# Routed experts of a fused layer: gate and down weights requested separately, narrow tiles' activation queued ahead of the next split

**Trace summary.** One profiled execution on the slowest core, in us unless ns is written; L12 is line 12 of the kernel. 1 busy time (PEld: TensorE's weight loads), 2 busy tenths in 40 slices (PEclk: granted clock), 3 DMA queues, 4 the chain that ended last, 5 costly groups with the idle time before them and its releaser, 6 DMA issues.

```text
span 770.3 us, 17687 instructions
## 1 busy us (share of the span) xinstructions
PE 724.1 (94%) x7456; PEld 605.2 (79%) x7456; DVE 454.8 (59%) x760; ACT 342.8 (45%) x657; POOL 330.6 (43%) x351
## 2 busy tenths in 40 slices
PE   6989999999978999999899998998999899999995
PEld 4757888878857878888787987997898788888883
DVE  4836484574553545588924765556556525767755
ACT  4244453453445543331103666666766643232142
POOL 0354665566483733011020454565555334454332
PEclk9988999999999999999979999999999999999998
DMA  8020021122032133001310387888787875433222
GB/s 296 33 70 3 30 87 55 31 71 71 30 96 72 44 111 111 27 0 36 129 55 1 124 291 275 279 305 290 276 303 277 301 249 177 122 107 112 67 83 82
DMA packets 53119, 99.71 MB, mean 129 GB/s; under 512 B 5104, under 2 KB 13808, under 8 KB 53040
## 3 DMA queue, kind: packets, MB, share of 16 engines
q1 hardware_dynamic: 47360, 79.96, 30.2%
q0 software_dynamic: 5680, 18.62, 7.6%
HBM read 79.95 MB, written 18.61 MB: 128 GB/s over the span
## 4 chain that ended last, share of the span: by engine, by line
PE 66%; DVE 13%; ACT 9%; DMA 6%; issue 3%; POOL 3%; SPq 0%; POOLq 0%; ACTq 0%; DVEq 0%
PE bank L611 19%; PE bank L347 12%; PE bank L635 9%; PE bank L526 6%; DMA RAW<-in_wgu 4%; PE bank L450 4%; DVE GL L192 4%; PE bank L425 4%; PE bank L1026 3%; ACT GH L191 2%; POOL xl L184 2%; PE bank L558 2%; ACT xh L183 1%; PE bank L1074 1%; DVE sg L587 1%
## 5 line engine op out<-in xcount | busy, mean ns | idle before, releaser
L184 POOL TENSOR_TENSOR xl<-RAW,xh 128x1024 fp32r<-128x1024 f32 x31 | 74.9, 2415 | 137.2 <-ACT xh L183 111.6
L611 PE MATMUL bank<-XH,GH 128*128 128x512 f32 x256 | 103.4, 404 | 3.1 <-ACT sg L585 3.1
L191 ACT ACTIVATE ah<-sg 128x512 fp32r<-128x512 f32 (+1 forms) x64 | 33.6, 525 | 159.8 <-DVE sg L587 149.2
L611 PE MATMUL bank<-XL,GH 128*128 128x512 f32 x256 | 101.3, 396 | 0.0
L611 PE MATMUL bank<-XH,GL 128*128 128x512 f32 x256 | 101.1, 395 | 0.0
L192 DVE TENSOR_TENSOR GL<-RAW,GH 128x1024 fp32r<-128x1024 f32 (+1 forms) x66 | 79.7, 1243 | 30.7 <-ACT GH L191 27.9
L963 POOL DMA_INDIRECT xg<-x1d,idxu x39 | 50.6, 1297 | 70.6 <-DVE idxu L944 31.3
L436 DVE TENSOR_TENSOR r<-bank,vst 128x256 f32<-128x256 f32 x64 | 26.7, 423 | 91.5 <-PE bank L425 90.9
L1026 PE MATMUL bank<-RH,GH 128*128 128x256 f32 x256 | 74.6, 291 | 0.3 <-DVE GL L192 0.3
L191 ACT ACTIVATE GH<-RAW 128x1024 fp32r<-128x1024 f32 (+1 forms) x68 | 65.5, 1007 | 20.5 <-DMA RAW<-in_wgu 14.5
L1026 PE MATMUL bank<-RL,GH 128*128 128x256 f32 x256 | 73.2, 286 | 0.0
(11 more groups left out here) (208 smaller groups left out, 1762.2 us busy)
## 6 DMA issues: line engine op xcount, KB each, us to landing
RAW<-in_wgu SPq DMA_DIRECT2D x23, 1024.0 KB
RAW<-in_wd SPq DMA_DIRECT2D x23, 512.0 KB
yd<-RAW SPq DMA_DIRECT2D x39, 256.0 KB
RAW<-in_wsgu SPq DMA_DIRECT2D x14, 512.0 KB
x<-in_xtok SPq DMA_DIRECT2D x16, 256.0 KB, 3.9
x1d<-x SPq DMA_DIRECT2D x16, 256.0 KB, 2.0
RAW<-in_wsd SPq DMA_DIRECT2D x8, 512.0 KB
out_x<-x SPq DMA_DIRECT2D x16, 256.0 KB, 2.0
```

The lines of the kernel that those rows point to most:

```text
L184: b = PO.op(lambda e: e.tensor_tensor(DL[:, p, :, :], draw[:, rawp(w), :, :], DH[:, p, :, :].bitcast(F32), ALU.subtract), a, dloaded[w], *f)
L191: a = AC.op(lambda e: e.activation(hi, src, ACT.Copy), *tokens, *free)
L611: t = PE.op(lambda e, b=b, k=k, c=c, wt=wt, xx=xx, n=n: e.matmul(bank[b][:], wt[:, p, k, c:c + 128], xx[h][:, k, :], start=(n == 1), stop= ...
```

**Timings so far.**

| what | before |
|---|---|
| median of 3 runs | 773.38 us (772.12 to 778.37) |
| profiled execution, its span | 772.09 us, 770.3 us |
| mean granted TensorE clock | 0.971 |
| TensorE busy | 724.1 us (94%) |
| VectorE, ScalarE, GpSimd busy | 59%, 45%, 43% |
| routed tiles on TensorE | about 430 to 630 us |
| wide tile, matmuls of gate/up (L1026), down (L1074), transposes (L1001) | 5.61, 2.74 to 2.8, 0.87 us |
| narrow tile, gate/up (L1043), down (L1074), transposes (L1001, L1057) | 2.79, 1.40, 0.44, 0.44 us |
| granted clock in 470:490, 530:550, 590:610 | 0.91, 0.91, 0.92; 1.00 in the other windows of 20 us |
| TensorE idle in the ten windows from 430 to 630 | 11.5 us of 200 |

**Reference program.**

```python
x = _layernorm(x + attn(x))
probs = softmax(x @ w_gate); topk_w, topk_ids = top_k(probs, 2); topk_w /= topk_w.sum(-1)
combine = sum(topk_w[..., None] * one_hot(topk_ids, 8), 1)
gu  = einsum('th,ehf->etf', x, w_gate_up)        # w_gate_up: 8 x 512 x 512
act = silu(gu[..., :256]) * gu[..., 256:]
eo  = einsum('eti,eih->eth', act, w_down)        # w_down: 8 x 256 x 512
routed = einsum('te,eth->th', combine, eo)
shared = silu_and_mul(x @ w_sh_gate_up) @ w_sh_down
x = _layernorm(x + routed + shared)
```

**Patch.**

`load(w)` becomes `load_gate(w)` and `load_down(w)`. The gate request waits only for the gate buffer's last split, the down request only for the down buffer's. In the loop the gate request of tile `j + 3` is queued at the end of iteration `j`'s gate/up, right after the split that frees its place, and ahead of the stores of the down product. In an iteration of a narrow tile, the activation of that tile is queued ahead of the next tile's gate split on ScalarE and VectorE. The gate/up matmuls wait for the half of the split weights (two of four k) that they read.

```diff
-        def load(w):
+        def load_gate(w):
...
-            if w == 3:
-                SP.wait(*scan_done[3])
-            else:
-                before = {2: 1}.get(w, w - 2)
-                SP.wait(*gdone_[before], *ddone_[before])
+            SP.wait(*(scan_done[3] if w == 3 else gdone_[{2: 1}.get(w, w - 2)]))
...
+        def load_down(w):
+
+            kind, n = items[w]
+            p = rawp(w)
+            SP.wait(*(scan_done[3] if w == 3 else ddone_[{2: 1}.get(w, w - 2)]))
...
+        def halves_of(w, k):
+
+            return gdone_[w][0:2] if k < 2 else gdone_[w][2:4]
...
-                                *free[b], *gdone_[w], *rdone_[j], inc=(n == 12))
+                                *free[b], *halves_of(w, k), *rdone_[j], inc=(n == 12))
...
         for j in range(RT + 1):
             if j < RT:
-                load(j + 6)
+                load_down(j + 6)
                 if j + 1 < RT:
                     turn_r(j + 1)
-                if j + 5 < len(items):
-                    split_g(j + 5)
                 turn = None
                 if ORDER[j] < FULL:
+                    split_g(j + 5)
                     gate_up_r(j)
                 else:
                     turn = gate_up_s(j)
+                    split_g(j + 5)
+                load_gate(j + 7)
             if j >= 1:
                 down_r(j - 1)
```

More of the change, by code:

```diff
@@ L144, in load_d, with gate, load @@
             dloaded[w] = SP.dma(draw[:, p, :, :], chunked(wsd[n * 256:n * 256 + 256, :]), d_rawd[p])
-        def load(w):
+        which = {}
+        def load_gate(w):
             kind, n = items[w]
             p = rawp(w)
-            if w == 3:
-                SP.wait(*scan_done[3])
-            else:
-                before = {2: 1}.get(w, w - 2)
-                SP.wait(*gdone_[before], *ddone_[before])
+            SP.wait(*(scan_done[3] if w == 3 else gdone_[{2: 1}.get(w, w - 2)]))
             if kind == "sh":
                 load_g(w, graw[:, p, :, :], d_raw[p])
+            else:
+                SP.wait(eid_tok[0])
+                s = d_raw[p]
+                s.count += 16
+                def gate(e):
+                    which[w] = e.value_load(eid[0:1, n:n + 1], min_val=0, max_val=7)
+                    return e.dma_start(graw[:, p, :, :], wgu[bass.ds(which[w], 1), :, :].rearrange("a (k p) n -> p (a k) n", p=128))
+                SP.items.append(("i", gate, s.sem, 16))
+                gloaded[w] = (s.sem, s.count)
+        def load_down(w):
+            kind, n = items[w]
+            p = rawp(w)
+            SP.wait(*(scan_done[3] if w == 3 else ddone_[{2: 1}.get(w, w - 2)]))
+            if kind == "sh":
                 load_d(w)
             else:
-                SP.wait(eid_tok[0])
-                s, sd = d_raw[p], d_rawd[p]
-                s.count += 16
+                sd = d_rawd[p]
                 sd.count += 16
[L164 to L169, removed]
+                SP.items.append(("i", lambda e: e.dma_start(draw[:, p, :, :], wd[bass.ds(which[w], 1), :, :].rearrange("a (k p) n -> p (a k) n", p=128)),
+                                 sd.sem, 16))
+                dloaded[w] = (sd.sem, sd.count)
+        def load(w):
+            load_gate(w)
+            load_down(w)
         def split_g(w, ks=(0, 2)):
@@ L612, in gate_up_steps @@
                                 bank[b][:], wt[:, p, k, c:c + 128], xx[h][:, k, :], start=(n == 1), stop=(n == 12)),
-                                *free[b], *gdone_[w], *(t2 for i in range(4 * q, 4 * q + 4) for t2 in xtok_[i]), inc=(n == 12))
+                                *free[b], *halves_of(w, k), *(t2 for i in range(4 * q, 4 * q + 4) for t2 in xtok_[i]), inc=(n == 12))
                         if k == 1:
@@ L990, in program @@
         split_g(4)
+        load_gate(6)
         rdone_, ydone = {}, {}
@@ L1044, in gate_up_s @@
                         bank[0][:], xx[:, p, k, 0:128], wt[:, pw, k, :], start=(n == 1), stop=(n == 12)),
-                        *free[0], *gdone_[w], *rdone_[j], inc=(n == 12))
+                        *free[0], *halves_of(w, k), *rdone_[j], inc=(n == 12))
             rfree[p] = t
@@ L1176, in program @@
                 split_d(base + 1)
-                load(base + 2)
+                load_down(base + 2)
                 load(base + 3)
```

**Estimate beforehand.** TensorE was taken to bound the routed stage; 9 of 10.3 us of waits and 3 to 4 of 5.4 us of clock, about 12.5 us, were to bring 773.4 to 761 us, range 755 to 769.

**Effect.** Change in run time: -2.5%.

The changed kernel takes 755.37 us (754.18 to 756.17), beside 774.63 us of the kernel before in the same comparison: a ratio of 0.9745, 95% interval 0.971 to 0.9781. That is 19.3 us less. The two profiled executions, 772.09 and 756.17 us, are 15.9 us apart.

A forecast was written before the change was run, and what follows sets the result against it.

The forecast's parts named there:

- The hole and its size: Routed stage: TensorE waits for the activation before transposing in each of 7 narrow tiles, 10.3 us; 9 expected to go.
- The change attacks both ends.: Narrow tiles: activation goes first, about 0.8 us beneath 2.8 us of down product; gate request leaves most of a tile earlier.
- Waiting only for the half of the split weights that is read: Split behind the activation, about 3.9 us, ends under down and transposes, 4.1 us; the wait per half gives more room.
- The clock: Routed stage: three windows near 0.91 behind holes cost about 1.8 us each, 5.4 us together; 3 to 4 us expected back.
- the prediction's terms: Routed stage: 9 us of waits and 3 to 4 us of clock, nothing from the shared expert's stage, about 12.5 us.
- The limit by transfers: Two wide tiles and a narrow one need 311 GB/s, above 307 in the densest window; part of the hole may return.
- The other side: Transfers set the pace, requests queue longer, held stores delay the loop; gaps at every tile, 776 us; slower by over 1%: 0.04.

**Why the prediction was right in its direction and too small in its size.**

**The main cause.** The gain comes from the request of the gate weights no longer waiting for GpSimd's split of the down weights. With the separate requests alone the kernel took 758.7 us, with the queue order alone 772.9 us, beside 773.1 us of the kernel before and 755.4 us of the whole change, so the requests alone bring 14.4 of the 17.7 us. Sending the gate request only 1.9 to 2.5 us ahead of the down request, at its old place in the queue and with the rest of the change kept, already gave 756.1 us.

**The hole and its size.** The prediction took the seven waits of TensorE for the narrow tiles' activation, 10.3 us in all, for the hole that the change closes, and expected 9 of them to go. All 10.3 us went, so this term was 1.3 us too small. TensorE was idle 11.5 us from 430 to 630 us before. In the windows after, it is idle 1.1 us in 600 to 620 us, at the end of the stage, and not at all from 440 to 600. The early weights did most of this and not the order: with the separate requests alone 3.1 of the 10.3 us were left.

**"The change attacks both ends."** This step was wrong. The queue order and the late request were counted as two causes side by side. The order alone moved the wait to the gate/up of the next tile (9.0 us in 11) and doubled ScalarE's wait for gate weights (14.5 to 29.2 us), with a ratio of 0.9992. The order pays only once the weights are early: 758.7 us without it and 756.1 us with it, both with gate/up waiting for the whole split. Waiting only for the half of the split weights that is read, expected to give the split more room, is worth 0.7 us more by the medians and 1.7 us by the length of the stage.

**The clock.** The prediction put 5.4 us of the stage down to the falls of the clock behind the holes and expected 3 to 4 of them back. The mechanism was right: all three windows of 20 us near 0.91 are at 1.00 after, and seven holes of 3.3 us, put in with the weights early, each brought a fall and cost 2.2 us beyond the wait. The Trainium skill, "TensorE: Matmul & The Clock Gate", Part 1, says that the array's clock has two levels, 1.2 and 2.4 GHz, and that activity is what releases the throttle. The trace agrees: a 5 us window right behind a long hole shows a granted clock of 0.50, and later ones 1.00. The size was not right on either side. A fall doesn't cost the 1.8 us that the prediction took from the 20 us windows: the 48 matmuls behind one hole took 7.16 us instead of 5.61, 1.55 us, so the three falls make about 4.6 us, and all of it came back.

**The sum.** The stage of the routed tiles, from the first narrow one on, became 16.5 us shorter (182.4 to 165.9), where the prediction's terms gave 12.5. TensorE's idle time fell by 10.4 us (11.5 to 1.1). The three falls are about 4.6 us. The last 1.5 us or so fit the loss of 0.2 us beyond the idle time at each of seven holes, a term that the prediction didn't have; it is taken from the run with seven holes of 1.0 us, which lengthened the stage by 8.2 us with 6.8 us of waits and the clock at 1.00. The prediction's own two terms in full, 10.3 and 5.4 us, make 15.7 us, near the 15.9 us between the two profiles. That is luck in part, as one term is too large and one is missing.

**The limit by transfers.** This is the step that failed, and that made the forecast too small. The prediction feared that 311 GB/s could not be had, since the densest window of 20 us showed 307 at a share of 0.89, and expected part of the hole to come back as late weights. It is the only reason it gives for counting 12.5 of its 15.7 us. None came back: a group of two wide tiles and a narrow one takes 23.3 us, where 23.6 were expected at TensorE's full speed. A mean over 20 us holds pauses of the queue, and is no capacity. Finer windows of the same trace of before show it (busy us of TensorE, clock, DMA share, GB/s):

```profile
470.00:475.00 5.00, 5.00 (x27) 1.00 1.02 386
475.00:480.00 5.00, 2.46 (x15) 1.00 0.36 122
480.00:485.00 5.00, 5.00 (x32) 0.66 0.96 315
...
490.00:495.00 5.00, 5.00 (x44) 1.00 0.50 194
...
510.00:515.00 5.00, 5.00 (x40) 1.00 1.04 386
```

The transfers came in bursts of 386 GB/s and then starved for want of a request: the gate weights were requested at 467.1 us and again only at 477.3 us. After the change, windows of 20 us from 450 to 590 us carry 291 to 340 GB/s, and TensorE loses nothing. The third row also shows the clock, at 0.66 right behind the hole. The Trainium skill, "HBM Reference", Specifications (TRN2), puts a core that streams alone at about 425 GB/s. The highest window of 20 us in the changed kernel is 340, so no run here tests that figure.

**What is left open.** 15.9 us are what the two profiled executions differ by. The medians differ by 19.3 us, or by 17.7 against the 773.09 us of a larger set of runs of before. Part of this lies outside the change: the four runs of the changed kernel took 756.2 and 756.1 us at a mean granted clock of 0.977, and 754.7 and 754.2 us at 0.984, although the profiled one at 0.977 shows 1.00 all through the routed stage. The profiled execution of before, 772.09 us, was one of its fastest (they reach 778), and the traces at hand don't say what the slower ones lost.

**The other side.** The strongest way to a slower kernel, that early requests only queue longer and that the stores held behind the gate request delay the loop, didn't come about. With the request ahead of the stores or behind them, the kernel took 755.4 and 756.1 us.

**What to carry to other kernels.**

When a hole lies on a loop of request, transfer, split and the next request, reordering the engine queues may only move the hole to the next instruction, as it did here; shorten the loop itself, first by asking for each buffer as soon as that buffer is free, not when its neighbour is. Before holding back a gain for the sake of bandwidth, look at windows shorter than one tile: a long window that mixes bursts with pauses shows how often the queue was fed, not what it can carry. Count a hole of TensorE together with the fall of the clock behind it.

**What the runs showed of the hardware.**

- The cost of a hole grows faster than its length. In this stage 7 holes of 1.0 us (6.8 in all) lengthened the stage by 8.2 us and left the clock at 1.00; 7 holes of 3.3 us (23.0 in all) lengthened it by 38.4 us. In the kernel before, the clock fell behind the holes of 2.5, 2.3 and 2.1 us, and not behind those of 1.4 and 0.3.
- Length isn't all of it: with the queue order alone, a hole of 2.9 us (near 537 us) was followed by windows at 1.00:

```profile
535.00:540.00 5.00, 2.41 (x16) 1.00 1.04 401
540.00:545.00 5.00, 4.66 (x39) 1.00 0.61 232
```

- In the changed kernel, requests of 1024 and 512 KB, gathers and stores together ran at 305 to 339 GB/s in windows of 20 us from 460 to 600 us (at 291 in the one from 510 to 530), with shares of 0.92 to 0.99, and no instruction of TensorE waited for them.
